# A cross-attention kernel on eight cores: new issue times for the same steps

## What was changed

All tables of issue times get new numbers; nothing else changes. The steps, their operands, their sizes and the waits that they name stay; the order on each engine changes where two steps swap, and so does the PSUM bank of a step where its turn changes. The core of the diff:

```diff
-LD_X = ((31,), (111,), (236,), (433,), (522,), (734,), (789,), (1085,))
+LD_X = ((31,), (107,), (288,), (320,), (568,), (721,), (789,), (1099,))
-LD_SHIFT = ((600, 715),)
+LD_SHIFT = ((442, 702),)
-V_STORE = ((299, 318, 437, 472, 720, 725, 739, 764, 769),)
+V_STORE = ((394, 447, 471, 544, 707, 712, 716, 769, 774),)
-M_LOAD = ((709,), (778,), (976,), (1134,), (1299,), (1464,), (1608,), (1712,))
+M_LOAD = ((696,), (783,), (923,), (1087,), (1239,), (1418,), (1560,), (1661,))
-LATE_AT = ((384, 401, 539),)
-V_AT = ((273, 292, 366, 438, 471, 493, 516, 597, 710),)
-Q_AT = ((244, 254, 263), (322, 346, 356), (419, 429, 457), (556, 570, 580), (638, 652, 700), (901, 917, 965), (1023, 1039, 1222), (1291, 1333, 1409))
+LATE_AT = ((384, 430, 560),)
+V_AT = ((281, 338, 366, 401, 457, 495, 538, 626, 734),)
+Q_AT = ((236, 246, 256), (315, 325, 356), (420, 447, 518), (582, 592, 607), (667, 686, 714), (871, 883, 917), (980, 1024, 1172), (1240, 1279, 1351))
 MAX_AT = (
-    (466, 489, 512, 534, 566), (592, 615, 648, 671, 696), (738, 763, 790, 817, 845), (941, 961, 981, 1016, 1054),
...
+    (491, 513, 533, 556, 578), (601, 621, 644, 676, 706), (745, 765, 791, 813, 847), (893, 913, 933, 969, 1011),
...
 SCORES = (
-    (754, 758, 772, 776, 786, 799, 803, 813, 826, 831), (840, 897, 899, 911, 915, 927, 934, 938, 946, 951),
...
+    (756, 758, 772, 777, 784, 788, 795, 800, 806, 811), (818, 844, 851, 857, 862, 869, 881, 898, 900, 909),
...
-DENS = ((853,), (990,), (1127,), (1307,), (1483,), (1601,), (1755,), (1858,))
+DENS = ((822,), (943,), (1077,), (1255,), (1431,), (1552,), (1706,), (1820,))
 NORMS = (
-    (985, 987, 1011, 1035, 1051, 1060, 1074, 1082, 1088, 1094), (1112, 1118, 1124, 1148, 1155, 1194, 1220, 1234, 1251, 1254),
...
-    (1880, 1882, 1892, 1898, 1921, 1935, 1938, 1949, 1955, 1961), (1972, 1979, 1984, 1991, 1997, 2011, 2014, 2025, 2031, 2037),
+    (928, 937, 940, 964, 976, 1004, 1006, 1018, 1034, 1041), (1062, 1064, 1074, 1098, 1109, 1144, 1146, 1182, 1193, 1198),
...
+    (1816, 1818, 1846, 1849, 1878, 1880, 1891, 1897, 1912, 1914), (1926, 1932, 1938, 1944, 1950, 1956, 1967, 1970, 1984, 1987),
...
-END = 2107
+END = 2060
```

More of the change, by code:

```diff
@@ L72 @@
 LD_TXT = ((7, 12, 16, 21),)
-LD_X = ((31,), (111,), (236,), (433,), (522,), (734,), (789,), (1085,))
+LD_X = ((31,), (107,), (288,), (320,), (568,), (721,), (789,), (1099,))
 LD_IP = ((26,),)
[L75 to L82, removed]
-LD_SHIFT = ((600, 715),)
-LD_WV = ((55,),)
[L85 to L89, removed]
@@ L90 @@
-V_STORE = ((299, 318, 437, 472, 720, 725, 739, 764, 769),)
+LD_SMALL = ((148,),)
+LD_ORDER = ((80,),)
+LD_OTH = ((121,),)
+LD_LATE = ((153,),)
+LD_IDENT = ((177,),)
+LD_DEN = ((726,),)
+LD_BCAST = ((778,),)
+LD_HALVES = ((632,),)
+LD_SHIFT = ((442, 702),)
+LD_WV = ((55,),)
+LD_WV_IP = ((284,),)
+LD_WV_OBJ = ((615,),)
+LD_WV_OTH = ((604,),)
+LD_WO = ((425,),)
+LD_BIAS = ((794,),)
+V_STORE = ((394, 447, 471, 544, 707, 712, 716, 769, 774),)
 Q_LOAD = (
-    (309, 322, 333, 346, 353, 375), (414, 420, 426, 442, 449, 484), (496, 509, 527, 539, 546, 563), (838, 844, 851, 857, 864, 870),
-    (960, 966, 987, 993, 1000, 1006), (1145, 1151, 1158, 1164, 1170, 1177), (1292, 1305, 1312, 1318, 1324, 1331),
-    (1470, 1476, 1483, 1489, 1496, 1513),
+    (300, 307, 313, 369, 375, 388), (399, 436, 464, 495, 507, 520), (537, 549, 555, 578, 585, 591), (816, 822, 829, 835, 842, 848),
+    (914, 935, 942, 948, 961, 967), (1064, 1093, 1104, 1110, 1117, 1123), (1220, 1227, 1252, 1265, 1271, 1284),
+    (1412, 1425, 1431, 1438, 1444, 1450),
@@ L95 @@
 )
 K_LOAD = (
-    (369, 382, 388, 394, 401, 407), (455, 466, 477, 490, 503, 516), (533, 552, 574, 581, 587, 594), (), (1012, 1019, 1025, 1032, 1038, 1044),
-    (), (1254, 1260, 1267, 1273, 1280, 1286), (),
+    (362, 382, 405, 412, 418, 429), (452, 458, 475, 482, 488, 501), (514, 561, 597, 609, 620, 626), (), (929, 955, 974, 980, 987, 993), (),
+    (1207, 1214, 1233, 1246, 1259, 1278), (),
 )
-M_LOAD = ((709,), (778,), (976,), (1134,), (1299,), (1464,), (1608,), (1712,))
+M_LOAD = ((696,), (783,), (923,), (1087,), (1239,), (1418,), (1560,), (1661,))
@@ L101 @@
 INV_STACK = (
-    (929, 941, 949), (1051, 1066, 1074), (1198, 1212, 1219), (1369, 1381, 1394), (1540, 1582, 1589), (1669, 1684, 1691), (1830, 1836, 1843),
-    (1920, 1932, 1940),
-)
[L105 to L109, removed]
@@ L110 @@
-SMALL_AT = ((310,),)
-TURN_AT = ((343,),)
-LATE_AT = ((384, 401, 539),)
-V_AT = ((273, 292, 366, 438, 471, 493, 516, 597, 710),)
-Q_AT = ((244, 254, 263), (322, 346, 356), (419, 429, 457), (556, 570, 580), (638, 652, 700), (901, 917, 965), (1023, 1039, 1222), (1291, 1333, 1409))
+    (878, 890, 898), (999, 1012, 1019), (1151, 1165, 1172), (1311, 1325, 1337), (1510, 1516, 1523), (1616, 1647, 1667), (1759, 1771, 1779),
+    (1874, 1888, 1896),
+)
+V_LOAD = ((854, 859, 864), (), (1026, 1030, 1071), (), (1306, 1318, 1348), (), (1571, 1673, 1678), ())
@@ new lines @@
+RES_LOAD = ((869,), (905,), (1343,), (1370,), (1566,), (1683,), (1823,), (1957,))
+OUT_STORE = ((1189,), (1332,), (1505,), (1630,), (1785,), (1920,), (2028,), (2059,))
+FIRST_AT = ((64, 120, 146, 172),)
+IP_AT = ((196, 212, 265),)
+SMALL_AT = ((303,),)
+TURN_AT = ((335,),)
+LATE_AT = ((384, 430, 560),)
+V_AT = ((281, 338, 366, 401, 457, 495, 538, 626, 734),)
+Q_AT = ((236, 246, 256), (315, 325, 356), (420, 447, 518), (582, 592, 607), (667, 686, 714), (871, 883, 917), (980, 1024, 1172), (1240, 1279, 1351))
@@ L115 @@
 MAX_AT = (
-    (466, 489, 512, 534, 566), (592, 615, 648, 671, 696), (738, 763, 790, 817, 845), (941, 961, 981, 1016, 1054),
-    (1097, 1120, 1157, 1190, 1213), (1239, 1258, 1278, 1301, 1329), (1398, 1421, 1450, 1479, 1529), (1554, 1577, 1597, 1623, 1648),
+    (491, 513, 533, 556, 578), (601, 621, 644, 676, 706), (745, 765, 791, 813, 847), (893, 913, 933, 969, 1011),
+    (1046, 1070, 1101, 1123, 1163), (1186, 1207, 1231, 1251, 1289), (1345, 1368, 1403, 1425, 1475), (1501, 1524, 1547, 1574, 1594),
@@ L118 @@
 )
-MT_AT = ((689,), (742,), (957,), (1114,), (1263,), (1443,), (1589,), (1697,))
+MT_AT = ((681,), (752,), (903,), (1066,), (1211,), (1390,), (1539,), (1646,))
 SCORES = (
[4 rows of a table removed]
[4 rows of a table added]
 )
-DENS = ((853,), (990,), (1127,), (1307,), (1483,), (1601,), (1755,), (1858,))
+DENS = ((822,), (943,), (1077,), (1255,), (1431,), (1552,), (1706,), (1820,))
 NORMS = (
[4 rows of a table removed]
[4 rows of a table added]
 )
 ATTENDS = (
-    (1066, 1101, 1151), (1162, 1266, 1284), (1379, 1425, 1461), (1468, 1540, 1585), (1703, 1732, 1743), (1826, 1847, 1885),
-    (1940, 1963, 1974), (2016, 2040, 2049),
+    (995, 1051, 1105), (1112, 1217, 1226), (1331, 1372, 1412), (1416, 1513, 1535), (1657, 1686, 1701), (1778, 1807, 1842),
+    (1883, 1917, 1934), (1959, 1989, 2004),
@@ L136 @@
 )
-O_AT = ((1175, 1198), (1343, 1362), (1512, 1558), (1627, 1655), (1783, 1805), (1908, 1923), (1999, 2059), (2074, 2086))
+O_AT = ((1129, 1151), (1295, 1312), (1460, 1481), (1578, 1602), (1730, 1751), (1866, 1900), (1972, 2009), (2027, 2040))
 LD_WK = ((7, 12, 16, 26),)
@@ L146 @@
 HI_WIP = ((122,),)
[L147 to L154, removed]
+HI_LATE = ((328,),)
+HI_WV = ((232,),)
+HI_WVIP = ((360,),)
+HI_WO = ((543,),)
+X_AT = ((205,), (273,), (374,), (536,), (636,), (821,), (934,), (1209,))
+K_HIGH = ((212, 215, 226, 244, 264, 284, 340, 404, 449, 580),)
@@ L155 @@
+K_MID = ((222, 229, 254, 267, 286, 311, 348, 414, 459, 646),)
+SMALL_COPY = ((318,),)
 Q_HIGH = (
-    (256, 266, 285), (345, 361, 377), (439, 445, 469), (570, 582, 622), (681, 687, 718), (950, 956, 977), (1051, 1079, 1250),
-    (1303, 1345, 1421),
+    (248, 258, 293), (342, 354, 382), (441, 463, 530), (600, 606, 649), (679, 708, 737), (895, 907, 944), (1016, 1054, 1203),
+    (1252, 1291, 1363),
 )
 Q_MID = (
-    (272, 291, 342), (367, 408, 414), (455, 475, 484), (614, 617, 645), (696, 707, 784), (988, 998, 1001), (1066, 1109, 1288),
@@ L161 @@
-    (1318, 1361, 1481),
-)
-MAX_HIGH = ((588,), (716,), (869,), (1085,), (1233,), (1368,), (1559,), (1671,))
-MAX_MID = ((620,), (725,), (913,), (1101,), (1248,), (1385,), (1573,), (1688,))
-MT_COPY = ((700,), (749,), (966,), (1124,), (1274,), (1454,), (1599,), (1703,))
+    (270, 290, 351), (371, 388, 419), (469, 479, 574), (615, 643, 694), (697, 828, 831), (931, 941, 1027), (1074, 1094, 1248),
+    (1267, 1325, 1409),
+)
+MAX_HIGH = ((597,), (730,), (882,), (1035,), (1185,), (1318,), (1509,), (1625,))
@@ L166 @@
+MAX_MID = ((618,), (743,), (893,), (1051,), (1201,), (1349,), (1519,), (1635,))
+MT_COPY = ((687,), (758,), (913,), (1077,), (1217,), (1401,), (1550,), (1651,))
 EXPS = (
[4 rows of a table removed]
-)
-DEN_COPY = ((900,), (1015,), (1152,), (1332,), (1508,), (1626,), (1780,), (1883,))
-INV_HIGH = ((923,), (1042,), (1192,), (1364,), (1535,), (1663,), (1806,), (1915,))
-INV_MID = ((937,), (1062,), (1207,), (1377,), (1550,), (1679,), (1819,), (1928,))
[4 rows of a table added]
+)
+DEN_COPY = ((848,), (968,), (1102,), (1280,), (1456,), (1577,), (1731,), (1845,))
@@ L175 @@
```

(64 more changed lines are left out.)

## The program it belongs to

```python
q = _heads(hidden_states @ to_q_w)
h_txt = _sdpa(q, _heads(ehs_txt @ to_k_w), _heads(ehs_txt @ to_v_w))
h_obj = _sdpa(q, _heads(ehs_obj @ to_k_object_w), _heads(ehs_obj @ to_v_object_w))
h_oth = _sdpa(q, _heads(ehs_oth @ to_k_others_w), _heads(ehs_oth @ to_v_others_w))
h_ip = _sdpa(q, _heads(ehs_ip @ to_k_ip_w), _heads(ehs_ip @ to_v_ip_w))
out = _merge(h_txt) + SCALE_OBJ * _merge(h_obj) + SCALE_OTH * _merge(h_oth) + SCALE_IP * _merge(h_ip)
out = out @ to_out_w + to_out_b
out = (out + residual) / RESCALE
```

## Baseline

| | before |
|---|---|
| time, median of 3 (lowest to highest) | 222.88 us (222.16 to 223.18) |
| profiled execution, its own time | 223.35 us |
| span of its slowest core (7) | 221.5 us |
| spans of the cores | 216.6 to 221.5 us |
| TensorE busy | 193.5 us, 87% |
| VectorE busy | 144.4 us, 65% |
| ScalarE busy | 124.9 us, 56% |
| GpSimd busy | 111.2 us, 50% |
| DMA | 34.98 MB, mean 158 GB/s |

### Profiler output for the unedited kernel

How to read it: one execution, slowest core, us unless ns; L and a number is a source line. 1 busy time by engine, 2 the same in 40 slices (tenths; PEclk the granted TensorE clock), 3 DMA queues, 4 the chain that set the end, 5 groups by cost and what they waited for, 6 DMA issues and landing times.

```text
span 221.5 us, 5076 instructions; the slowest of 8 cores (216.6 to 221.5 us)
## 1 busy us (share of the span) xinstructions
PE 193.5 (87%) x1906; PEld 151.2 (68%) x1906; DVE 144.4 (65%) x263; ACT 124.9 (56%) x293; POOL 111.2 (50%) x166
## 2 busy tenths in 40 slices
PE   0669999999958497999989999999999999989884
PEld 0559988989847365666755976886787658555543
DVE  3436551267546554347978997999787975769752
ACT  3356776651544384497773894577693867721230
POOL 0003898894377213169683477526373434636260
PEclk9996999999988965699999999999999999999999
DMA  5999727999997819918953648464820370402203
GB/s 120 281 298 346 242 89 198 210 230 275 228 276 141 212 56 231 243 53 195 201 142 91 161 155 222 98 200 85 189 93 28 102 192 1 136 22 95 62 0 118
DMA packets 25215, 34.98 MB, mean 158 GB/s; under 512 B 3192, under 2 KB 21200, under 8 KB 25168
## 3 DMA queue, kind: packets, MB, share of 16 engines
q1 hardware_dynamic: 24184, 32.09, 55.3%
q10 hardware_dynamic: 1008, 2.58, 4.0%
HBM read 16.08 MB, written 3.85 MB: 90 GB/s over the span
## 4 chain that ended last, share of the span: by engine, by line
PE 43%; DMA 15%; SPq 11%; DVE 9%; POOL 7%; ACT 7%; issue 6%; ACTq 1%; POOLq 0%; DVEq 0%
PE t_ps L810 8%; PE t_ps L781 7%; PE r_ps L797 7%; DMA q_stack<-q_part 6%; DMA wip_land<-in_wk 5%; PE a_ps L745 4%; PE b_ps L770 4%; SPq L532 4%; SPq L544 3%; DVE p_sb L1043 3%; PE t_ps L823 3%; DMA v_rows<-v_tmp 2%; POOL k_blk L1071 2%; DVE m_sb L1029 2%; PE t_ps L826 2%
## 5 line engine op out<-in xcount | busy, mean ns | idle before, releaser
L1043 DVE TENSOR_TENSOR p_sb<-r_ps,p_sb 120x512 f32<-120x512 f32 x80 | 52.1, 684 | 12.8 <-PE r_ps L797 12.5
L1029 DVE TENSOR_REDUCE m_sb<-a_ps 128x8 f32<-128x616 f32 x80 | 45.9, 615 | 22.2 <-PE a_ps L745 22.0
L923 ACT ACTIVATE p_sb<-b_ps 120x512 f32<-120x512 f32 x80 | 45.7, 598 | 12.4 <-PE b_ps L770 11.9
L770 PE MATMUL b_ps<-q_stack,k_stack 108*120 108x256 bf16 x160 | 31.7, 296 | 4.8 <-DMA k_stack<-in_k_shift 2.2
L797 PE MATMUL r_ps<-inv_stack,bcast_sb 96*120 96x256 bf16 x160 | 30.8, 284 | 2.3 <-DVE p_sb L1043 2.1
L1119 POOL TENSOR_TENSOR att_lo<-t_raw,att_hi 128x256 fp32r<-128x256 f32 x24 | 17.5, 732 | 26.4 <-ACT t_raw L953 26.3
L745 PE MATMUL a_ps<-k_stack,q_stack 96*128 96x120 bf16 x320 | 25.2, 225 | 3.3 <-DVE m_sb L1032 1.6
L797 PEld LDWEIGHTS r_ps<-inv_stack,bcast_sb 96*120 96x120 bf16 x160 | 16.4, 132 | 15.5 <-DVE p_sb L1043 8.3
L770 PEld LDWEIGHTS b_ps<-q_stack,k_stack 108*120 108x120 bf16 x160 | 19.0, 142 | 10.8 <-ACT p_sb L923 4.4
L745 PEld LDWEIGHTS a_ps<-k_stack,q_stack 96*128 96x128 bf16 x320 | 20.5, 103 | 6.8 <-issue 3.3
L1063 POOL TENSOR_TENSOR x_lo<-x_sb,x_hi 128x512 fp32r<-128x512 f32 x8 | 10.5, 1317 | 28.9 <-ACT x_hi L867 28.7
(11 more groups left out here) (121 smaller groups left out, 396.9 us busy)
## 6 DMA issues: line engine op xcount, KB each, us to landing
q_stack<-q_part SPq DMA_DIRECT2D x48, 168.0 KB, 3.9
x_sb<-in_x_t SPq DMA_DIRECT2D x8, 384.0 KB, 5.5
k_stack<-k_blk SPq DMA_DIRECT2D x18, 157.5 KB, 4.6
xres<-in_x SPq DMA_DIRECT2D x8, 320.0 KB, 3.5
out<-xres SPq DMA_DIRECT2D x8, 320.0 KB, 2.3
inv_stack<-inv_part SPq DMA_DIRECT2D x24, 64.0 KB, 2.3
q_stack<-m_t SPq DMA_DIRECT2D x8, 126.0 KB
v_rows<-v_tmp SPq DMA_DIRECT2D x6, 160.0 KB, 5.2
```

What stands on the lines that cost most here:

```text
L770: last = nc.tensor.matmul(pair(b_ps, n)[:, h, :], key_slot(b, 2 * u + h), q_stack[:, i, 2 * u + h, :], start=True, stop=True)
L923: nc.scalar.activation(p_pair(n), pair(b_ps, n), ACT.Exp, scale=SCALE).then_inc(exp_done, 1)
L1029: nc.vector.tensor_reduce(dst(first, first + 1), src[:, :, :, at:at + n], AX.X, ALU.max)
L1043: nc.vector.tensor_tensor(p_pair(n), pair(r_ps, n), p_pair(n), ALU.mult).then_inc(p_done, 1)
```

## On the chip

The edit cost 0.99% of the run time.

| | before | after |
|---|---|---|
| time, median of 20 runs (lowest to highest) | 222.94 us (221.46 to 226.88) | 225.59 us (223.59 to 240.37) |
| ratio, 95% interval | | 1.0099 (1.0072 to 1.0126) |
| profiled execution, its own time | 223.35 us | 223.64 us |
| span of its slowest core | 221.5 us | 221.6 us |
| TensorE busy on that core | 193.5 us | 191.3 us |

The kernel became slower by 1.0%. The profiled execution of after is one of its fastest (223.64 against a median of 225.59 us), so its end says little: it shows where time moves, and the ratio says how much is lost.

A forecast was written before the change was run, and what follows sets the result against it. TensorE was taken to bound the kernel once the first batch's scores start. From 222.9 us, about 2 us needing no better clock and 1.3 us, half of another 2.7, were subtracted: 219.6 us, range 216.6 to 222.8.

The forecast's parts named there:

- TensorE bounds the kernel from the first scores on: From the first batch's scores TensorE works almost without a gap and the other engines follow; no size given.
- the end is set by when that stretch starts: The end follows from the start of TensorE's near gapless stretch and the clock in it; end 4.7 us earlier in tables.
- the first normalisation comes 5.7 us earlier: Read from the new tables, a unit being about 0.1 us: first normalisation 5.7 us earlier, end 4.7 us earlier.
- 2 us of the gain need no better clock: The part of the planned gain counted in full, about 2 us, as it needs no better clock.
- the half of another 2.7 us: Half of the other 2.7 us of planned gain was counted, 1.3 us in the sum.
- 853 and 990 beside 87.13 and 101.00 us: Two sums' entries in the old tables beside their measured starts, with a table unit taken as about 0.1 us.
- the first denominators, planned 3.1 us earlier: First denominators 3.1 us earlier in the tables; 2.2 us assume full clock, as the slot behind shrinks from 44 to 22 units.
- The total of TensorE's idle time ahead of the steady part hardly changes: Moving TensorE's projections, values and late keys later hardly changes its total idle time in the stretch before the scores.
- Work moved later makes a drop of the clock likelier to be short: Projections, values and late keys moved into the stretch before the scores make a clock drop likelier to be short; no size.
- the drop that was looked at: Slowest core, 72 to 96 us: clock 0.78 and 0.65, with over 3 us idle in the first half.
- The named rival: Worst core's clock stays 0.65 and later projections delay a query stack behind 0.6 us issues: 224 us; slower by over 0.5%, 0.15.
- a clock that stays at 0.65 from 84 to 96 us: Half of the rival to 224 us: the worst core's clock stays at 0.65 in the stretch where the loss was seen.

## Afterwards

### Why the prediction was wrong: it took times of a plan for times of the chip, and overlooked the first wait

The forecast was 219.6 us (216.6 to 222.8), faster with a chance of 0.69. Measured were 225.59 us against 222.94, 1.0% slower.

**The main cause.** The new order of the start makes TensorE stand still for 2.4 to 5.1 us ahead of the first maxima scores (the first batch's matmuls for the row maxima), on every core. Two things make the gap. SyncE's six DMAs that stack the first batch's keys have six others among them instead of one, so the last is issued at 44.7 instead of 41.1 us. And two steps that were ready, a tile of values and a chunk of the third batch's queries, stand in TensorE's fixed order behind the scores that wait; the chunk had stood ahead of them before. With the start alone put back in the old order, and everything behind it new, the kernel took 221.73 us and the gap was gone: a ratio of 0.9948 to before where the whole change had 1.0089 in the same group of runs. The start costs 1.4%, about 3.1 us. (This also puts back the PSUM banks of those steps; the run with the key DMAs, next, changes no bank.) Each part, undone alone, moves the start of the work behind it. With the last four key DMAs issued in a row the first maxima scores started at 48.4 instead of 50.3 us and the first normalisation 1.5 us earlier. With only the chunk of queries moved ahead of the waiting scores the ratio fell from 1.0079 to 1.0011. Their exact shares stay open: the key DMAs were timed in a group of runs in which another kernel's ratio read 1.2% lower than later, so what they gain in time isn't shown, and no kernel has just these two undone. The last key DMA is also issued right behind the 480 KB load of the output weights; whether that slows its landing was not tried apart.

**TensorE bounds the kernel from the first scores on, and the end is set by when that stretch starts.** Half right. The start of that stretch, at the first normalisation, moved by +2.6 us (97.6 to 100.2, mean of the cores), and the end by +0.1 us in the profiled executions and +1.3 us over all that count (218.8 to 220.1). The part behind the first normalisation is not of fixed length: 121.9 us before, 119.4 after. That is not because the start came late. With only the start put back, the first normalisation came at 98.6 us and the rest took 120.3 us; with everything up to the first normalisation put back it came at 98.7 us and the rest took 122.2. So a shorter rest goes with the new order between the first maxima scores and the first normalisation, by a cause that is not shown, and the prediction had no term for it.

**By the tables the first normalisation comes 5.7 us earlier, and 2 us of the gain need no better clock.** This is the step that failed. Both terms of the sum, the 2 us and the half of another 2.7 us, came from the new tables; in their place the first normalisation came 2.6 us later and the time grew by 2.65 us. The agreement of the old tables with the old trace (853 and 990 beside 87.13 and 101.00 us) was taken as leave to read the new ones in the same way. The new tables have the first maxima scores at 491, 25 units later than before, and the diff shows it. It was passed over in favour of the later entries, which promised gains. On the chip they started at 50.3 us, 1.2 us behind even this plan, and the first denominators, planned 3.1 us earlier, started 2.9 us later. A plan's later entries rest on its earlier ones, so one late landing moved them all.

**The total of TensorE's idle time ahead of the steady part hardly changes.** This failed too. From 45 to 100 us TensorE was idle for 8.7 us before and 10.6 us after (mean of the cores), 1.9 us more.

**Work moved later makes a drop of the clock likelier to be short.** It did shorten the drop that was looked at: from 72 to 84 us the mean clock of the cores rose from 0.71 to 0.80, though from 84 to 100 us it fell from 0.86 to 0.82. But the work was moved out of the wait ahead of the first maxima scores, and opened a gap there. From 45 to 60 us the mean clock fell from 1.00 to 0.86, and TensorE's busy time from 14.7 to 10.9 of 15 us. The Trainium skill, page "TensorE: Matmul & The Clock Gate", section "HAM oscillation — how this bites in real kernels", describes waits for a DMA across which TensorE is throttled again, so that the next work starts cold. This trace agrees on six of the eight cores: eight matmuls behind the gap take 0.89 to 0.96 us, where they take 0.59 us at the full clock. On the two others, behind gaps of 3.2 us, they take 0.58 us.

**The price of the clock, and why it isn't the whole loss.** With the two steps moved into the gap, the clock of this stretch stayed at 0.82 to 0.83 and the first maxima scores late, and the kernel was still 0.6% faster than with the whole change. So it isn't the slow matmuls alone that cost. (The clock from 72 to 84 us was better too, 0.97 instead of 0.80, but of the 1.2 to 1.5 us gained at the first normalisation 0.8 to 1.2 us were there by 74 us.) SyncE issues in order: its wait for the blocked queries, 1.0 to 3.8 us and absent before, holds the loads of the small value weights behind it. The small values start at 74.5 instead of 70.2 us, and TensorE's wait for the second batch's maxima grows from 1.3 to 1.9 us (mean of the cores; 3.13 us on the slowest). That this wait of SyncE is the link is argued from the order and from the chunk of queries, which alone brought 0.7% and left at most 0.7 us of it; it was not tried by itself.

**The named rival.** "The projections moved later delay a stack of queries, behind in-order issues, 224 us" came nearest. A stack of queries is delayed behind in-order issues, as it says. But it lacks the first link, the keys' own DMAs, and its other half, a clock that stays at 0.65 from 84 to 96 us, did not come: the slowest core had 0.86 there. The measured time is above its 224 us. Slower by over 0.5% had been given a chance of 0.15.

### What to carry to other kernels

In a kernel whose engines follow a fixed order, look first at the earliest step that waits for a DMA. List what stands behind it on its engine and is already ready, and what stands among the DMAs it waits for. A ready step behind it can be worth more than its own length when another in-order queue waits for that step: here moving 1.0 us of work forward brought 0.7%, about 1.5 us. And a schedule's planned times are a model's output: compare the earliest entries of the new plan with the old one before trusting the late ones, because a gain at the end of a plan is only as good as its first landing.

### What the runs showed that was not expected

The clock recovers within the next stretch: from 60 to 72 us all cores of after are back at 1.00, a stretch in which before was at 0.91 on average. A clock drop moved earlier thus replaced one there.

Issuing one of the key DMAs takes SyncE about 0.6 us as a rule: before, five in a row take 3.08 us. After, three in a row take 3.23 us, and with the last four issued in a row they take 3.70. One issue thus takes 1.3 to 1.4 us more than the others; the cause stays open.

The kernel before itself took 224.9 us in one group of runs, 223.0 us in a second on the same chip and 222.8 us in a third on another, and one kernel's ratio read 0.9917 in the first and 1.0033 in the third. The intervals of single groups (under 1% wide) do not cover that; a difference of 1% between kernels has to be read within one group.
